# Decoder layer on one core: where cross attention applies its two layer normalisations (GpSimd or ScalarE)

## The diff under test

POOL no longer applies the two normalisations in the first and the steady turns. DVE writes the negated means to a small tile, POOL multiplies it with rstd, and ACT applies each tile as `rstd * x + shift`. On ACT the applies are moved later, one behind each following evacuation `p`; those left over come at the end of the turn. The final turn keeps its applies on DVE.

```diff
--- before.py
+++ after.py
@@ -123,7 +123,8 @@
                 dve.sem_inc(started, 1)
         return dve.tensor_scalar(out, x, mean_var[:, t, 0:1], rstd[:, t:t + 1], ALU.subtract, ALU.mult)
 
-    return {"measure": measure, "aggregate": aggregate, "prepare": prepare, "power": power, "apply": apply}
+    return {"measure": measure, "aggregate": aggregate, "prepare": prepare, "power": power, "apply": apply,
+            "mean": mean_var[:, :, 0], "rstd": rstd, "rstd_ready": rstd_ready}
 
 
 def three_products(pe, out, lhs, rhs, first, last):
@@ -1793,16 +1794,21 @@
 
     def late_scores(order):
 
-        late, held = [], []
+        late, held, applied = [], [], []
         for item in order:
             if item[0] == "s" and item[1]:
                 held.append(item)
+                continue
+            if item[0] in ("x2", "out") and order[0][0] == "p":
+                applied.append(item)
                 continue
             late.append(item)
             if item[0] == "p":
                 late += held
                 held = []
-        return late
+                late += applied[:1]
+                applied = applied[1:]
+        return late + applied
 
 
     def late_drains(order):
@@ -1847,6 +1853,8 @@
         small = sb("small", [P, 5, TT])
         ln_y = layer_norm(sb, sem, "c_y", TT)
         ln_z = layer_norm(sb, sem, "c_z", TT)
+        y_shift = sb("y_shift", [P, TT])
+        z_shift = sb("z_shift", [P, TT])
         o_low = sb("o_low", [P, L])
         wide = sb("wide", [P, TT, P])
         oT = sb("oT", [P, FT, L])
@@ -1872,6 +1880,8 @@
         inv_ready = sem("c_sum_inverted")
         wide_ready = sem("c_inverse_widened")
         on_pool = sem("c_pool_may_go_on")
+        negated = sem("c_norm_mean_negated")
+        shifted = sem("c_norm_shift_ready")
         ph_ready = sem("c_pT_high_ready")
         scored = sem("c_head_scored")
         pv_done = sem("c_pv_product_done")
@@ -1982,6 +1992,9 @@
                                 pool.tensor_tensor(X1[:, t, :], X1[:, t, :], b_out[:, :], ALU.add).then_inc(xb_ready, 1)
                     elif what == "yaggregate":
                         ln_y["power"](pool, j)
+                        pool.wait_ge(negated, 2 * j + 1)
+                        pool.wait_ge(ln_y["rstd_ready"], j + 1)
+                        pool.tensor_tensor(y_shift[:, :], y_shift[:, :], ln_y["rstd"][:, :], ALU.mult).then_inc(shifted, 1)
                     elif what == "rms":
                         pool.wait_ge(ms2_ready, j + 1)
                         pool.tensor_tensor(small[:, 1, :], small[:, 1, :], minus_half[:, :], ALU.pow).then_inc(r2_ready, 1)
@@ -1990,8 +2003,9 @@
                         pool.tensor_tensor(XB[:, m, :], XB[:, m, :], b_ffn[:, :], ALU.add).then_inc(xb3_ready, 1)
                     elif what == "zaggregate":
                         ln_z["power"](pool, j)
-                    elif what == "x2" and work is not final:
-                        ln_y["apply"](pool, XB[:, m, :], XB[:, m, :], m, j, on_pool).then_inc(x2_ready, 1)
+                        pool.wait_ge(negated, 2 * j + 2)
+                        pool.wait_ge(ln_z["rstd_ready"], j + 1)
+                        pool.tensor_tensor(z_shift[:, :], z_shift[:, :], ln_z["rstd"][:, :], ALU.mult).then_inc(shifted, 1)
                     elif what == "quantize" and work is not final:
                         if m == 0:
                             pool.wait_ge(xs_ready, j * TT + TT)
@@ -2002,8 +2016,6 @@
                         pool.wait_ge(step, j * S + TT + 5 + m)
                         pool.sem_inc(on_pool, 1)
                         pool.tensor_scalar(XN[:, m, :], XN[:, m, :], -ROUND, 127.0, ALU.add, ALU.min).then_inc(q_ready, 1)
-                    elif what == "out" and work is not final:
-                        ln_z["apply"](pool, XB[:, m, :], XB[:, m, :], m, j, on_pool).then_inc(out_ready, 1)
 
             turn(0, first)
             with turns(nc, pool, 1, B) as i:
@@ -2035,6 +2047,16 @@
                         u = slice((m % 2) * D2, (m % 2 + 1) * D2)
                         act.wait_ge(pv_done, (head_count(i, m) + 1) * KT)
                         act.activation(o_low[u, :], ps[D2:P, 7, :], ACT.Copy).then_inc(olow_ready, 1)
+                    elif what == "x2" and work is not final:
+                        if m == 0:
+                            act.wait_ge(shifted, 2 * j + 1)
+                        act.activation(XB[:, m, :], XB[:, m, :], ACT.Identity, bias=y_shift[:, m:m + 1],
+                                       scale=ln_y["rstd"][:, m:m + 1]).then_inc(x2_ready, 1)
+                    elif what == "out" and work is not final:
+                        if m == 0:
+                            act.wait_ge(shifted, 2 * j + 2)
+                        act.activation(XB[:, m, :], XB[:, m, :], ACT.Identity, bias=z_shift[:, m:m + 1],
+                                       scale=ln_z["rstd"][:, m:m + 1]).then_inc(out_ready, 1)
                     elif what == "square":
                         act.wait_ge(x2_ready, j * TT + m + 1)
                         if m:
@@ -2107,6 +2129,7 @@
                         ln_y["measure"](dve, XB[:, m, :], m, j)
                     elif what == "yaggregate":
                         ln_y["aggregate"](dve, j)
+                        dve.tensor_scalar(y_shift[:, :], ln_y["mean"], -1.0, None, ALU.mult).then_inc(negated, 1)
                     elif what == "rms":
                         dve.wait_ge(ss2_ready, j * TT + TT)
                         dve.tensor_scalar(small[:, 1, :], small[:, 0, :], 1.0 / E, 1e-6, ALU.mult, ALU.add).then_inc(ms2_ready, 1)
@@ -2149,6 +2172,7 @@
                         ln_z["measure"](dve, XB[:, m, :], m, j)
                     elif what == "zaggregate":
                         ln_z["aggregate"](dve, j)
+                        dve.tensor_scalar(z_shift[:, :], ln_z["mean"], -1.0, None, ALU.mult).then_inc(negated, 1)
 
             turn(0, first)
             for f in range(FT):
```

## The program it belongs to

```python
def _layernorm(x, axis=-1, eps=1e-05):
    m = jnp.mean(x, axis=axis, keepdims=True)
    v = jnp.var(x, axis=axis, keepdims=True)
    return (x - m) / jnp.sqrt(v + eps)
...
    x = _layernorm(x + _L0_attn_ref(x, ...), axis=-1)
    x = _layernorm(x + _L0_xattn_ref(ctx_1024, x, mask_BxS2_bk0, ...), axis=-1)    # the one called y in the kernel
    x = _layernorm(x + _L0_ffn_ref(x, ...), axis=-1)                              # the one called z
...
    def _L0_ffn_ref(x, w_int8, weight_scale, bias):
        w_deq = w_int8.astype(jnp.float32) * weight_scale
        x_norm = simple_rms_norm(x)
        x_q = activation_quant(x_norm)
        return jnp.einsum('bsd,od->bso', x_q, w_deq) + bias
```

## The kernel as it stood

| | before |
|---|---|
| median of 3 executions | 3308.62 us (3306.91 to 3312.48) |
| profiled execution, its own time | 3307.44 us |
| span in the trace | 3305.6 us |
| busy PE | 2924.7 us (88%) |
| busy DVE | 1896.8 us (57%) |
| busy ACT | 1623.4 us (49%) |
| busy POOL | 1417.7 us (43%) |
| granted TensorE clock, mean | 0.954 |

### Its profile

One profiled execution on the slowest core, in us unless ns is written; L12 is line 12 of the kernel. 1 busy time (PEld: TensorE's weight loads), 2 busy tenths in 40 slices (PEclk: granted clock), 3 DMA queues, 4 the chain that ended last, 5 costly groups with the idle time before them and its releaser, 6 DMA issues. The chain is left out here.

```text
span 3305.6 us, 45359 instructions
## 1 busy us (share of the span) xinstructions
PE 2924.7 (88%) x14112; PEld 2369.9 (72%) x14112; DVE 1896.8 (57%) x3155; ACT 1623.4 (49%) x2870; POOL 1417.7 (43%) x1096
## 2 busy tenths in 40 slices
PE   6889889887699999999499999959898998888984
PEld 5777777776588887888378888847677777766773
DVE  4566565665422212222356676558778788787784
ACT  5666666666311111111145455447656666566561
POOL 3677676677142333333144444410333343243232
PEclk9999999998799999999799999979999999999997
DMA  4334333333410001110227767866344344434441
GB/s 131 87 89 111 98 93 90 93 88 87 150 51 26 16 35 38 38 38 26 89 105 204 198 192 203 233 168 151 103 122 124 115 119 121 120 109 129 124 116 53
DMA packets 224328, 353.95 MB, mean 107 GB/s; under 512 B 28009, under 2 KB 95729, under 8 KB 224258
## 3 DMA queue, kind: packets, MB, share of 16 engines
q1 hardware_dynamic: 224258, 353.07, 37.9%
HBM read 193.58 MB, written 109.07 MB: 92 GB/s over the span
## 5 line engine op out<-in xcount | busy, mean ns | idle before, releaser
L459 POOL TENSOR_TENSOR a_pT_l<-a_pT,a_pT_h 128x512 fp32r<-128x512 f32 (+1 forms) x384 | 418.7, 1120 | 201.1 <-ACT a_pT_h L554 201.1
L2033 ACT ACTIVATE c_pT_h<-c_ps 128x512 fp32r<-128x512 f32 x512 | 304.3, 596 | 231.7 <-PE c_ps L2197 218.8
L2081 DVE TENSOR_TENSOR c_pT_l<-c_ps,c_pT_h 128x512 fp32r<-128x512 f32 x512 | 340.4, 683 | 77.2 <-ACT c_pT_h L2033 76.7
L1009 ACT ACTIVATE m_g_f<-m_bank,m_b 128x512 f32<-128x512 f32 x128 | 88.0, 688 | 573.1 <-PE m_bank L134 573.1
L1060 DVE CAST m_g_h<-m_g_f 128x512 fp32r<-128x512 f32 x128 | 71.1, 560 | 498.8 <-ACT m_g_f L1009 498.8
L2075 DVE TENSOR_REDUCE c_nmax<-c_ps 128x1 f32<-128x1024 f32 x260 | 315.9, 1215 | 62.0 <-PE c_ps L2190 62.0
L953 POOL TENSOR_TENSOR m_g_l<-m_g_f,m_g_h 128x512 fp32r<-128x512 f32 x128 | 167.8, 1313 | 396.9 <-DVE m_g_h L1060 396.9
L2197 PE MATMUL c_ps<-identity,c_pr 128*128 128x128 f32 x2048 | 317.4, 279 | 18.8 <-DVE c_pT_l L2081 8.9
L2023 ACT ACTIVATE c_pr<-c_ps,c_nmax 128x1024 f32<-128x1024 f32 x260 | 289.6, 1114 | 71.2 <-DVE c_nmax L2075 69.2
L2197 PEld LDWEIGHTS c_ps<-identity,c_pr 128*128 128x128 f32 x2048 | 256.2, 143 | 93.6 <-DVE c_pT_l L2081 15.6
L2206 PE MATMUL c_ps<-c_pT_l,c_VS 128*128 128x512 f32 x512 | 232.0, 453 | 81.6 <-DVE c_pT_l L2081 61.9
(11 more groups left out here) (244 smaller groups left out, 7348.5 us busy)
## 6 DMA issues: line engine op xcount, KB each, us to landing
c_KS<-k_halves SPq DMA_DIRECT2D x67, 512.0 KB
c_VS<-v_halves SPq DMA_DIRECT2D x66, 512.0 KB, 4.6
v_halves<-p_V SPq DMA_DIRECT2D x16, 2048.0 KB, 7.2
c_QS<-q_halves SPq DMA_DIRECT2D x67, 256.0 KB
c_KM<-k_halves SPq DMA_DIRECT2D x67, 256.0 KB
a_QS<-a_q_h SPq DMA_DIRECT2D x256, 64.0 KB, 2.0
a_KS<-a_k_h SPq DMA_DIRECT2D x256, 64.0 KB, 2.0
k_halves<-p_kT_h SPq DMA_DIRECT2D x32, 512.0 KB, 7.8
```

The costliest lines, as they stand in the source:

```text
L459: pool.tensor_tensor(pT_l[:, m % 2, piece(j)], pT[:, m % 2, piece(j)], pT_h[:, m % 2, piece(j)].bitcast(F32), ALU.subtract).then_inc(pl_re ...
L2033: act.activation(pT_h[:, (m * KT + k) % RING, :], bank[bank_of(n)], ACT.Copy).then_inc(ph_ready, 1)
L2081: dve.tensor_tensor(pT_l[:, slot, :], bank[bank_of(n)], pT_h[:, slot, :].bitcast(F32), ALU.subtract)\
```

## Timing with the edit

Run time stayed within half a per cent, up by 0.28%.

The changed kernel takes 3317.51 us (median of 13 executions, 3312.46 to 3326.56) against 3306.91 us for the kernel before (13 executions, 3305.77 to 3312.48). The ratio is 1.0028, 95% interval 1.0021 to 1.0036: slower by about 9 us.

What follows compares the result with a forecast made beforehand. PE (TensorE) was taken to set the pace, with ACT next fullest. The terms 0.4 + 0.25 + 0.2 = 0.85 us a turn, times 7 = 6 us, were cut to 4.4 for absorption: 3313.0 us, range 3304 to 3326.

Steps and rivals of the forecast that it cites:

- POOL's relief: POOL's applies, about 16.6 us a turn, leave POOL; it has idle time and little waits for it, so almost nothing freed.
- The applies cost about 0.6 us each: ACT gains eight tiles a turn, priced by its square of the same tile (0.63): about 5 us a turn, mostly in holes.
- 0.4 us a turn for y: First normalisation: the later two tiles enter a dense stretch on ACT and put 0.4 us a turn on the path.
- 0.25 us a turn for z: Second normalisation: one apply precedes the last evacuation, where ACT idled only 0.35 us and PE waited 0.98: 0.25 us.
- 0.2 us a turn for the negations: Tiny DVE negation ahead of an evacuation's rest, about 0.1 us each, twice a turn: 0.2 us.
- Some will be absorbed: The ring of banks absorbs some of the summed 6 us, so 4.4 us is taken.
- The way to the other side: ACT's wait for POOL's tile delayed PE's next evacuation; removal, 7 x 0.9 us, outweighs ACT's added work; faster: chance 0.2.

## Review

### Why the prediction was right, and which terms were off

The main cause of the slowdown: two of the eight tiles that ACT took over in a turn, the fourth of the first normalisation (y) and the first of the second (z), stand where ACT has no idle time, in front of an exponential and an evacuation that TensorE waits for. They delay TensorE by 0.68 and 0.53 us a turn, 8.5 us in the seven steady turns, the loop (the start of each matmul against that of the same one before). With only these two tiles given back to POOL the kernel took 1.0005 times as long as before (0.9996 to 1.0014); with only these two on ACT, 1.0018 (1.0009 to 1.0027); the whole change measured 1.0028 (1.0021 to 1.0036) and, repeated, 1.0019 (1.0009 to 1.0028).

- **Direction and size.** 3313.0 us was forecast, 4.4 us above the kernel before, with a range of 3304 to 3326; measured 3317.51, about 9 to 10 us above. The range held, the rise was half of the measured one, and slower, which is what came, had only 0.34 of the chances against 0.46 for within 0.2%.
- **POOL's relief is worth nothing.** Right. POOL lost 112 us of work, and nothing that PE waits for came earlier: in both profiled executions of the change PE is, by the median of the seven turns, nowhere in a turn ahead of the kernel before by more than 0.2 us.
- **The applies cost about 0.6 us each.** Too low: 0.81 us, of which 0.71 counts back to back. The price had been read from a square of the same tile, which has no per-partition scale and shift.
- **0.4 us a turn for y.** The place was right (the later tiles, in the dense stretch), the size too small: one tile alone costs 0.68 us, nearly its whole duration back to back, because ACT has no gap in which to catch up before PE needs the bank.
- **0.25 us a turn for z.** Right in mechanism, half in size: PE's wait for the rest of the turn's last evacuation went from 0.98 to 1.51 us. The 0.35 us of idle time before that evacuation was taken off the tile's 0.6. But the tile is longer, 0.72 us back to back, and started 0.19 us after the exponential in front of it had ended: 0.72 + 0.19 - 0.35 = 0.56 us.
- **0.2 us a turn for the negations.** Too high. On DVE each puts off what stands behind it by 0.05 us (0.15 against 0.10 from the operation in front), and PE by about 0.04, 0.08 a turn.
- **"Some will be absorbed", 6 us cut to 4.4.** Wrong. What a tile delays PE by is carried through the turn: PE is later by the same amount at the next steps, for it is busy nearly all the time. The per-turn sum should have been 0.68 + 0.53 + 0.08 = 1.3 us, 9.0 us in all.
- **The way to the other side**, about 3302 us, by the removal of ACT's 0.92 us wait for POOL's first tile. It took that wait as gain in full and ACT's new work at nothing. The gain was not there either: ACT now waits 0.68 us for the shift at the same place, and neither wait holds up PE.
- **What was not thought of.** How often TensorE runs at half clock changes with the kernel. With only y on ACT the kernel had y's delay in every turn and took the time of before (ratio 1.0000, 0.9991 to 1.0009), at a mean clock of 0.9571 against 0.9531 and with 3 stretches at half clock in the loop instead of 11. The change with z's first tiles moved behind the last evacuation also took the time of before (1.0000, 0.9991 to 1.0009), at 0.9564 against 0.9523. In the change itself this gain is smaller: 0.9544 against 0.9523 in the repeat, 0.9534 in the first measurement. So that the measured 9 to 10 us equal the sum of the delays is in part luck: in the profiled execution the loop grew by only 6.4 us, a gain of 2.6 us by the clock being taken off the 9.0, and 1.7 us came from ahead of the loop, which the sum does not have.

Open: why fewer stretches fall to half clock in the kernels with a part of the applies on ACT or with z's tiles later. Of the nine that the kernel before has and that with only y on ACT lacks, four begin at a turn's last value product, five inside a turn; no run changed the clock alone. That the clock hides the delays is read from the profiled executions, matmul by matmul, and from mean clocks; it was not tested by itself. Open too: in both profiles of the changed kernel the loop begins 1.7 us later after the first matmul than in the profile before, in phases whose work the change leaves alone, while in the five other kernels it begins 0.1 to 1.4 us earlier. Nothing here tells scatter from an effect of the change.

### What to carry to other kernels

When work moves to an engine that is half idle on average, look at the exact slot of each piece: how much idle time stands between it and the next instruction that the bottleneck engine waits for. Here six of eight pieces were free, one cost nearly its full duration and one two thirds of it; the delay by the latter went away when it was moved behind the evacuation instead of in front of it. Price the new instruction by one of its own form, with the same kinds of operands. And where differences are below half a per cent, set the granted clock of the runs beside their times before a time is read as a cost of the change.

### What the runs showed of the hardware

- An activation of 128x512 took 596 ns as a plain evacuation, 632 ns as a square, 716 ns with one per-partition operand and 810 ns with two.
- POOL needs 2076 ns for the same tile that ACT applies in 810 ns and DVE (in the final turn) in 540 ns.
- The number of stretches at half clock in the loop went from 3 to 12 between kernels whose matmuls are the same. One cost PE 1.4 to 1.6 us inside a turn and 0.5 to 0.6 us at the end of a turn, of which 0.6 to 0.9 us were left on average at the loop's end; with only y on ACT this took about 5 us off the loop, over half of what the change adds.
